# Exponentials by tile in an attention stage, and a regrouped front in a selective-scan stage

**Profiler page.** One profiled execution on the slowest core, in us unless ns is written; L12 is line 12 of the kernel. 1 busy time (PEld: TensorE's weight loads), 2 busy tenths in 40 slices (PEclk: granted clock), 3 DMA queues, 4 the chain that ended last, 5 costly groups with the idle time before them and its releaser, 6 DMA issues. The chain is left out here.

```text
span 6777.4 us, 91490 instructions
## 1 busy us (share of the span) xinstructions
PE 5814.1 (86%) x24940; PEld 1859.7 (27%) x24940; DVE 5406.2 (80%) x6675; ACT 3991.0 (59%) x4755; POOL 4800.1 (71%) x3312
## 2 busy tenths in 40 slices
PE   5999998999999999999999998577878787878768
PEld 2222222222222222222222222222323232323235
DVE  7777777777777777777777775599999999999986
ACT  3666665666666666666666666355555555555533
POOL 3888877888877888877888887066666666666651
PEclk8999999999999999999999999799888888888899
DMA  1000000000000000000000000133333333333321
GB/s 54 0 1 1 0 1 1 0 1 1 0 1 1 0 1 0 0 1 0 0 1 0 0 1 7 35 127 123 125 125 124 123 122 123 125 125 124 125 79 50
DMA packets 80620, 293.21 MB, mean 43 GB/s; under 512 B 6741, under 2 KB 8704, under 8 KB 79872
## 3 DMA queue, kind: packets, MB, share of 16 engines
q1 hardware_dynamic: 78988, 289.68, 12.5%
q10 hardware_dynamic: 1396, 0.70, 0.0%
HBM read 279.87 MB, written 10.49 MB: 43 GB/s over the span
## 5 line engine op out<-in xcount | busy, mean ns | idle before, releaser
L371 POOL TENSOR_TENSOR prob_sums<-prob_sums,probs 128x512 f32<-128x512 f32 x2560 | 3255.9, 1272 | 627.5 <-ACT probs L508 456.6
L399 DVE TENSOR_REDUCE block_max<-ring 128x1 f32<-128x512 f32 x4096 | 2602.6, 685 | 678.6 <-PE ring L548 671.3
L508 ACT ACTIVATE probs<-scores,qk_scale 128x1024 f32<-128x1024 f32 x2048 | 2204.8, 1111 | 1319.2 <-PE scores L570 1214.1
L1177 POOL TENSOR_TENSOR l_state_c<-l_state,l_bc_rows 128x1024 f32<-128x1024 f32 x512 | 1205.9, 2355 | 843.9 <-DVE l_state L1148 843.9
L548 PE MATMUL ring<-k_stack,q_stack 96*128 96x512 f16 x4096 | 1572.0, 390 | 158.3 <-DVE k_stack L410 115.9
L584 PE MATMUL out_acc<-probs,v_tiles 128*32 128x512 f32 x8192 | 1497.1, 609 | 84.1 <-POOL prob_sums L371 78.9
L570 PE MATMUL scores<-q_stack,k_stack 98*128 (+1 forms) x4096 | 1410.7, 385 | 37.5 <-DVE xn_batch L452 9.2
L965 PE MATMUL l_y_acc<-l_state_c,l_ident 128*128 128x512 f32 x2048 | 1090.4, 669 | 298.8 <-POOL l_state_c L1177 298.3
L585 PE MATMUL out_acc<-probs,ones_sq 128*1 128x512 f32 x2560 | 1315.0, 595 | 0.0
L1148 DVE TENSOR_TENSOR_SCAN l_state<-l_decay,l_h_in 128x1024 f32<-128x1024 f32 x512 | 1169.4, 2284 | 20.4 <-ACT l_decay L1062 8.0
L1062 ACT ACTIVATE l_decay<-l_delta,l_A 128x504 f32<-128x504 f32 x1024 | 661.1, 704 | 482.4 <-DVE l_state L1148 478.7
(11 more groups left out here) (219 smaller groups left out, 3871.4 us busy)
## 6 DMA issues: line engine op xcount, KB each, us to landing
l_bc_rows<-l_bc_dram SPq DMA_DIRECT2D x256, 1024.0 KB, 5.2
x_all<-in_x SPq DMA_DIRECT2D x4, 2048.0 KB, 15.0
out<-out_tile SPq DMA_DIRECT2D x32, 256.0 KB, 2.0
l_bc_dram<-l_bc_rank SPq DMA_DIRECT2D x32, 64.0 KB, 1.6
conv_wt<-in_l_wt SPq DMA_DIRECT2D x1, 576.0 KB, 4.4
conv_wr<-in_l_wr SPq DMA_DIRECT2D x1, 576.0 KB, 4.8
qk_w<-in_qk_w ACTq DMA_DIRECT2D x1, 256.0 KB
l_w_in<-in_l_w_in SPq DMA_DIRECT2D x1, 256.0 KB
```

Of the source, the lines that this page charges most:

```text
L371: nc.gpsimd.tensor_tensor(PA[:, q, :], src(0) if i == 0 else PA[:, q, :], src(e), ALU.add).then_inc(sum_done, 1)
L399: nc.vector.reduce_max(M8[:, n % DT, n // DT:n // DT + 1], bank, AX.X).then_inc(free, 1)
L508: nc.scalar.activation(P[:, j % NP, :, :], S[:, 2 * (j % 2):2 * (j % 2) + 2, :], ACT.Exp, scale=t.qk_scale[:, 1:2]).then_inc(exp_done, 1)
L1177: nc.gpsimd.tensor_tensor(HC[:, v % RING], HS[:, v % RING], rows, ALU.mult).then_inc(hc_done, 1)
```

**Starting point.**

| what | value |
|---|---|
| median of 3 runs | 6782.48 us (6773.97 to 6786.59) |
| profiled execution | 6779.3 us, span 6777.4 us |
| PE / DVE / ACT / POOL busy | 86% / 80% / 59% / 71% |
| 170 to 4420 us (attention): PE, DVE, ACT, POOL busy of 4250 us | 3869.14, 3202.26, 2714.22, 3389.28 |
| 4700 to 6600 us (scan, mostly): the same of 1900 us | 1486.64, 1706.91, 997.63, 1152.64 |
| one GpSimd product of 128x1024 in the scan stage | 2355 ns, 512 of them |

**Reference program.**

```python
# layer 0, 4 heads of 32 channels, computed here over the 4096 pixels of an image
xn = group_norm(x)
q, k, v = split(einsum('oc,bchw->bohw', qkv_w, xn) + qkv_b)
attn = softmax(einsum('bhcd,bhce->bhde', q, k) * C ** -0.5, axis=-1)
out = einsum('oc,bchw->bohw', proj_w, einsum('bhde,bhce->bhcd', attn, v)) + proj_b + xn
...
# layer 2, windows of 8x8 tokens, d_in 256, d_state 16
tn = layernorm(t)
xi, z = split(tn @ W_in + b_in)
xc = silu(conv4(xi) + conv_b)
dr, Bm, Cm = split(xc @ W_x)
delta = softplus(dr @ dt_w + dt_b)
# for each token: h = exp(delta * A) * h + (delta * xc) * B ;  y = sum_n h * C
y = (y + xc * D) * silu(z)
out = y @ W_out + b_out + x
```

**Modification.** In the attention every score tile has its own semaphore count: TensorE asks for one free bank at a time, ScalarE takes the exponential of one 128x512 tile at a time, and GpSimd and the value matmuls wait for tiles, not for pairs.

In the scan stage the front is spread over two chunks. Its head (`lead`: centre, variance, norm, convolutions) is now for the chunk after next and stands at units 8 to 13, with the convolutions behind the sums of units 10 and 11; the rest (`front`) is for the next chunk. The z matmuls stand ahead of TensorE's wait for the gate, and the output projection follows the silu of z. Softplus and the product with x are no longer formed in PSUM by VectorE: ScalarE makes |d|, relu(d), exp(-|d|), 1+e, its rest and the logarithm, GpSimd does two subtractions, an addition and the product with x, and ScalarE copies that product to PSUM after the last `l_h_in` of the chunk. `delta` has two buffers; `x_sq` and `rstd` share one.

```diff
@@ attention, GpSimd
-                        if i == 0 or e // 2 != SUMMED[i] // 2:
-                            pool.wait_ge(exp_done, ex.value(e // 2 + 1))
+                        pool.wait_ge(exp_done, ex.value(e + 1))
@@ attention, ScalarE
-                        act.wait_ge(b_mm, bm.next())
-                        nc.scalar.activation(P[:, j % NP, :, :], S[:, 2 * (j % 2):2 * (j % 2) + 2, :], ACT.Exp,
-                                             scale=t.qk_scale[:, 1:2]).then_inc(exp_done, 1)
+                        for k in range(2):
+                            act.wait_ge(b_mm, bm.next())
+                            nc.scalar.activation(P[:, j % NP, k, :], S[:, 2 * (j % 2) + k, :], ACT.Exp,
+                                                 scale=t.qk_scale[:, 1:2]).then_inc(exp_done, 1)
@@ attention, TensorE
             def pair_scores(h, c, j, i):
-                if i == 0:
-                    pe.wait_ge(exp_done, exf.next())
+                pe.wait_ge(exp_done, exf.next())
                 e = 2 * j + i
                 m = nc.tensor.matmul(S[:, 2 * (j % 2) + i, :], ...)
-                if i == 1:
-                    m.then_inc(b_mm, 1)
+                m.then_inc(b_mm, 1)
...
-                pe.wait_ge(exp_done, ex.value((e + 1 if final else e + 2) // 2 + 1 - ago * PAIRS))
+                pe.wait_ge(exp_done, ex.value((e + 1 if final else e + 2) + 1 - ago * ET))
@@ scan, TensorE (as it stands after)
+            def lead(n, v, busy):
+                if v == 8:
+                    if busy:
+                        pe.wait_ge(dp_read, dpr.next())
                     nc.tensor.matmul(PF[:, 1, :], centre[:], X[:, cols(n)], start=True, stop=True).then_inc(cen_mm, 1)
+                if v == 9:
                     pe.wait_ge(squared, sq.next())
                     nc.tensor.matmul(PF[:, 0, :], avg[:], XSQ[:], start=True, stop=True).then_inc(var_mm, 1)
+                if v == 12:
                     pe.wait_ge(normed, nrm.next())
                     convolve(1)
+                if v == 13:
+                    convolve(0)
+            def front(q, v, back):
+                if v == 5: ...   # B, C and the rank, after the residual add
+                if v == 6: ...   # delta's projection
+            def z_project():
+                for h in (1, 0):
+                    pe.wait_ge(xc_done, xc.next())
+                    nc.tensor.matmul(PF[:, h, :], w_in[:, DI + h * 128:DI + (h + 1) * 128], tokens, start=True, stop=True).then_inc(z_mm, 1)
...
                     if v == 2:
+                        if more:
+                            z_project()
                         if back:
                             pe.wait_ge(gated, gt.next())
...
+                    if v == 3:
+                        if more:
+                            zs.n += DH
+                        if back:
+                            pe.wait_ge(zs_done, zs.value())
+                            project_out()
                     if v >= 2:
                         accumulate(v - 2)
...
-                    if v == 3 and back:
-                        if more:
-                            pe.wait_ge(var_ln, vln.value(1))
-                        project_out()
                     if more:
-                        front(i + 1, 1 - q, v, True)
+                        front(1 - q, v, back)
+                    if more2:
+                        lead(i + 2, v, True)
@@ scan, ScalarE
+                if v == 8:
                     act.wait_ge(dp_mm, dpm.next())
                     nc.scalar.activation(EX[:], PF[:], ACT.Abs).then_inc(abs_done, 1)
+                    nc.scalar.activation(RL[:], PF[:], ACT.Relu).then_inc(dp_read, 1)
...
-                    nc.scalar.copy(DEL[:], PF[:]).then_inc(del_copied, 1)
+                if v == UNITS - 1:
+                    act.wait_ge(dx_done, dxd.next())
                     if busy:
+                        hbd.n += UNITS
+                        act.wait_ge(hb_done, hbd.value())
+                    nc.scalar.copy(DTX[:], REST[:]).then_inc(dtx_done, 1)
@@ scan, VectorE
-                    if v == 2 and back:
-                        gate(1 - q)
-                    if v == 3 and more:
+                    if v == 12 and more2:
                         normalise()
-                    if v == 4 and back:
-                        residual(i - 1)
-                    if v == 13 and more:
-                        softplus()
...
                     nc.vector.tensor_tensor_scan(flat(HS[:, v % RING]), flat(DA[:, v % RING]), flat(HB[:]), 0.0, ALU.mult, ALU.add).then_inc(scanned, 1)
-                    if v == UNITS - 1 and more:
-                        delta_x(1 - q)
+                    if v == 1 and back:
+                        gate(1 - q)
+                    if v == 4 and back:
+                        residual(i - 1)
@@ scan, GpSimd
+            def softplus(v, q):
+                if v == 8:
+                    pool.wait_ge(less_done, lsd.next())
+                    nc.gpsimd.tensor_tensor(REST[:], REST[:], EX[:], ALU.subtract).then_inc(rest_step, 1)
+                if v == 10:
+                    pool.wait_ge(ln_done, lnd.next())
+                    nc.gpsimd.tensor_tensor(DEL[:, q], DEL[:, q], RL[:], ALU.add).then_inc(rest_step, 1)
+                if v == 11:
+                    rst.n += 2
+                    pool.wait_ge(rest_step, rst.value())
+                    nc.gpsimd.tensor_tensor(DEL[:, q], DEL[:, q], REST[:], ALU.subtract).then_inc(del_done, 1)
+                if v == 12:
+                    pool.wait_ge(del_done, dld.next())
+                    nc.gpsimd.tensor_tensor(REST[:], DEL[:, q], XC[:, q], ALU.mult).then_inc(dx_done, 1)
```

More of the change, by code:

```diff
@@ L372, in chunk @@
                         sm.n += 1
-                    ex.n += PAIRS
+                    ex.n += ET
                     pv.n += SLOTS
-                heads(pool, chunk, lambda h: [(ex, PAIRS), (pv, SLOTS), (sm, ADDS)])
-            batches(pool, batch, [(ex, PAIRS * CHUNKS), (pv, SLOTS * CHUNKS), (sm, ADDS * CHUNKS)])
+                heads(pool, chunk, lambda h: [(ex, ET), (pv, SLOTS), (sm, ADDS)])
+            batches(pool, batch, [(ex, ET * CHUNKS), (pv, SLOTS * CHUNKS), (sm, ADDS * CHUNKS)])
         @block.vector
         def _(dve):
-            for s, k in ((ring_free[0], 1), (ring_free[1], 1), (ring_free[2], 1), (exp_done, 2), (pv_done, 2 * SLOTS), (sum_done, ADDS), (o_copied, 1), (primed, 1)):
+            for s, k in ((ring_free[0], 1), (ring_free[1], 1), (ring_free[2], 1), (exp_done, 4), (pv_done, 2 * SLOTS), (sum_done, ADDS), (o_copied, 1), (primed, 1)):
                 nc.vector.memset(M4[:, 0:1], 0.0).then_inc(s, k)
@@ L518, in chunk @@
                     sm.n += ADDS
-                heads(act, chunk, lambda h: rc.per([lays[h, 1, more]]) + [(bm, PAIRS), (pv, SLOTS), (sm, ADDS), (lns, 1)])
+                heads(act, chunk, lambda h: rc.per([lays[h, 1, more]]) + [(bm, ET), (pv, SLOTS), (sm, ADDS), (lns, 1)])
                 copy_sums()
@@ L640, in chunk @@
                     rc.advance(lay)
-                    ex.n += PAIRS
+                    ex.n += ET
                     sm.n += ADDS
-                heads(pe, chunk, lambda h: rc.per([lays[h, 1, more]]) + [(mc, 1), (mrd, 1), (exf, PAIRS), (ex, PAIRS), (sm, ADDS), (oc, 1)])
+                heads(pe, chunk, lambda h: rc.per([lays[h, 1, more]]) + [(mc, 1), (mrd, 1), (exf, ET), (ex, ET), (sm, ADDS), (oc, 1)])
                 for k in range(SLOTS - sum(len(x) for x in slot_late.values()), SLOTS):
@@ L888, in mamba @@
         cv_mm, xc_done, z_mm, zs_done, bc_mm, bc_copied, dp_mm = (sem(n) for n in ("cv_mm", "xc_done", "z_mm", "zs_done", "bc_mm", "bc_copied", "dp_mm"))
-        abs_done, exp_done, plus_done, ln_done, rest_step, delta_step, del_copied, dtx_done = (sem(n) for n in
-            ("abs_done", "exp_done", "plus_done", "ln_done", "rest_step", "delta_step", "del_copied", "dtx_done"))
+        abs_done, dp_read, exp_done, plus_done, less_done, ln_done, rest_step, del_done, dx_done, dtx_done = (sem(n) for n in
+            ("abs_done", "dp_read", "exp_done", "plus_done", "less_done", "ln_done", "rest_step", "del_done", "dx_done", "dtx_done"))
         bc_stored, bc_loaded = sem("bc_stored"), [sem(f"bc_loaded{i}") for i in range(RING)]
@@ L896, in chunks @@
         def chunks(eng, step, per_chunk):
[L898 to L902, removed]
+            step(0, 0, False, True, True)
+            with counted_loop(eng, (NCH - 4) // 2, *[(t, 2 * k) for t, k in per_chunk]) as turn:
+                step(turn * 2 + 1, 1, True, True, True)
+                step(turn * 2 + 2, 0, True, True, True)
+            step(NCH - 3, 1, True, True, True)
+            step(NCH - 2, 0, True, True, False)
+            step(NCH - 1, 1, True, False, False)
         cols = lambda n: bass.ds(n * CH, CH)
@@ L922, in _ @@
         def _(pe):
-            dtx, sq, vln, nrm, ad, xc, zs, bcc = (Tally() for _ in range(8))
```

(138 more changed lines are left out.)

39 lines of the change are left out of this document (18 added, 21 removed).

**Estimate beforehand.** The prediction took VectorE's queue to set the scan's pace and ScalarE's extra attention time to vanish mostly in idle time. From 6782 us it took 235 us (scan) and 30 us (attention): 6517 us, range 6425 to 6630.

**After the run.** New time over old: 0.9457, so faster.

The changed kernel takes 6409.52 us (median, 6408.69 to 6412.06) against 6779.11 us; the ratio is 0.9457, 95% interval 0.9445 to 0.9469. It is 370 us faster; the forecast was 6517 us.

A forecast was written before the change was run, and what follows sets the result against it.

The forecast's parts named there:

- the attention's gain: Attention, 128 rounds of 16 score pairs: exponentials cut in two and tiles released earlier were counted as -30 us.
- the losses expected in the scan: Scan: GpSimd's four added operations would bring back about 35 us as waits at the gate and a longer prologue.
- The main cause, the scan: Scan: work and waits leaving VectorE's queue, 8.7 us a chunk, would save 269 us over 31 chunks, net 235 us.
- the residual add's wait for the output projection: Scan, VectorE: this wait, 86.9 us in 28 chunks (3.10 each), should end because the projection would be done.
- ScalarE's extra time: Attention: two exponentials of 512 columns for one of 1024 add 470 us, most of it vanishing in ScalarE's idle time.
- one wait of TensorE: Attention: the wait behind the split of the stacks, 85.8 us in 92 waits, should shrink by up to 0.4 us a round.
- The strongest case against: Attention: ScalarE's exponentials run back to back while TensorE waits, all 470 us land on the path, 7017 us; slower 0.04.

**Why the prediction was wrong, and where it was right.**

The forecast was 6517 us with a range from 6425; measured were 6409.5 us. The direction and the larger term held, and the time came out 107 us lower. Two terms failed: the attention's gain, by 70 us, because GpSimd's wait for the score tiles was put at nothing, and the losses expected in the scan, with which its gain was put at 235 us where 271 came out.

**The main cause, the scan: -271 us.** The forecast said that VectorE's queue sets the pace of the scan and that the change takes 8.67 us a chunk out of it (two softplus operations and the product with x, the wait for GpSimd's rest of the logarithm, the residual add's wait for the output projection): 269 us over 31 chunks. This held. After the change VectorE has its two operations a unit, the gate, the norm and the residual add left, and nearly no idle time; the stage went from 2223.5 to 1952.3 us. From one residual add to the next it took 67.71 us before and 58.98 us after on average, 8.72 us less a chunk. That VectorE is the pace was tested by giving it three useless products a chunk: they lasted 5.1 us together, 0.7 us of new waits came with them, and the scan took 175 us longer, 5.5 us a chunk. TensorE's mean granted clock in the stage rose as well (0.88 to 0.95 of full speed). The operations and the wait for GpSimd left VectorE's queue with the code that was moved; the residual add waited for TensorE, and no run shows whether that wait would have ended without the higher clock.

**The losses that did not come: 35 us forecast, 6 us found.** This step said that GpSimd, with four more operations of 2.36 us a chunk, would be late for the gate, and that the prologue would grow. The prologue did: the first product of the scan starts 42.7 us after the first front matmul instead of 36.5 us. The waits at the gate did not come: VectorE idles 0.0 us ahead of it in 29 chunks. The profile before had the numbers for this: a GpSimd product takes 2.355 us and a unit of VectorE 1.228 + 2.284 = 3.51 us, so GpSimd wins back 1.16 us a unit, and four buffers let it lag meanwhile. As an estimate from these numbers, with one added operation each at units 8, 10, 11 and 12, its lag peaks near 3.6 us and is nearly gone at unit 15, while the gate comes after unit 1 of the next chunk. In one chunk of the trace GpSimd has caught up at 5246.6 us and the gate starts at 5250.8 us. The term was a guess, and should have been worked out unit by unit.

**The attention: 30 us forecast, 100 us found (95 us with the attention's part put alone into the kernel before).** The step priced ScalarE's extra time and one wait of TensorE, the one behind the split of the next head's stacks, which stands in ScalarE's queue behind a pair of exponentials. This wait was priced rightly: the first exponential now starts before the second score tile is there, the pair is done 1.24 us after its second score matmul starts instead of 1.52 us, and the wait fell from 115.9 to 81.7 us over the run, 34 us. ScalarE's extra time was put too high without harm. The forecast took 470 us from two lengths of 0.670 us; two exponentials of 0.689 us overlap and take 1.26 us instead of 1.11, ScalarE's busy time for them rose by 289 us (2204.8 to 2494.1), and it went into ScalarE's idle time.

The step that failed is what the forecast left out: GpSimd, which adds up 22 tiles a round in 21 additions of 1.27 us and was priced nowhere. Its additions take the same 3.4 ms in every kernel, and it idled 554.2 us for exponentials before and 449.6 us after. Two things shorten that idle time: a tile finished sooner, and a tile that may be added before its partner is done. With the early start kept but all consumers waiting for pairs, 30 of the 100 us remained, the size of the forecast. Among the three consumers that wait for single tiles, only GpSimd counts: with its wait alone put back to pairs the kernel took 6476.3 us, 67 us more than the changed kernel, and with its wait alone by tile and the other two by pair 6410.5 us, as fast as the change with all three. The early start is needed as well: with tiles handed on singly but both exponentials started only when the pair of scores was complete, 41 us of the gain remained by the medians (6468.8 us; 47 us in the profiled execution). TensorE shows the effect of GpSimd's release as its wait for the last sum of a round, 78.9 us before and 30.6 us after.

**What stays open.** TensorE's booked idle time in front of the ring's scores, the value matmuls and the scores fell by 74.5 us in all (158.3 + 84.1 + 37.5 to 124.6 + 37.9 + 42.9), so 26 of the 100 us lie in time that the profile books as busy TensorE. No run shows which of the scan's rearrangements (z ahead of the gate, the convolutions behind the sums, the residual add one scan later) ended the residual add's wait, or whether TensorE's higher clock had a share in it.

**The strongest case against** was that ScalarE's extra time, forecast at 470 us, would land on the path. It did not: ScalarE still idled 731 us in 3000 us of the attention after the change, and the attention became shorter.

The Trainium skill ("ScalarE: Activation LUTs", What ACT_TABLE_LOAD costs) gives an activation 186 ns plus 0.833 ns an element, and some 93 ns for a pointer operand; as an estimate from that page 512 columns with a scale held in a column take 706 ns. The trace agrees within 3%: 689 ns, and 1111 ns for 1024, where the same sum gives 1132.

**What to carry to other kernels.**

Before pricing a producer that is cut in two, list every consumer of its output and look for one with a long serial chain of work that idles for it. Here the finer release paid at that consumer alone (67 us), and the other two could have kept the coarse one. An idle time that shrinks with the stage is no proof; a run that gives the finer release to one consumer only is. In a stage with one engine at the pace, each operation and wait in its queue can be added up from the rows, and an operation moved to a slower engine is free as long as that engine wins back its lag before the next point that needs it. Put a number on that lag unit by unit instead of taking off a round sum for it.

**What the runs showed of the hardware.**

An operation of VectorE can cost more beside a busy GpSimd, and slow GpSimd in turn. In the run that gave VectorE three useless products a chunk, each product read `xc` from SBUF with both operands. VectorE, then GpSimd, in that run (start us, length us):

```profile
5258.45 1.97 DVE L1159 TENSOR_TENSOR l_y_gated<-l_xc 128x1024 f32<-128x1024 f32 x1
...
5264.01 2.00 DVE L1159 TENSOR_TENSOR l_y_gated<-l_xc 128x1024 f32<-128x1024 f32 x1
...
5269.60 1.20 DVE L1159 TENSOR_TENSOR l_y_gated<-l_xc 128x1024 f32<-128x1024 f32 x1
```

```profile
5256.97 2.37 POOL L1193 TENSOR_TENSOR l_state_c<-l_state,l_bc_rows 128x1024 f32<-128x1024 f32 x1
5259.30 3.34 POOL L1186 TENSOR_TENSOR l_log_rest<-l_delta,l_xc 128x1024 f32<-128x1024 f32 x1
5262.59 5.62 POOL L1193 TENSOR_TENSOR l_state_c<-l_state,l_bc_rows 128x1024 f32<-128x1024 f32 x2
5269.77 3.24 POOL L1193 TENSOR_TENSOR l_state_c<-l_state,l_bc_rows 128x1024 f32<-128x1024 f32 x1 [1.55 <-DVE l_state L1152]
```

The product takes 1.20 us where it starts ahead of GpSimd's operation (5269.60) and about 2.0 us where one is running (5258.45, 5264.01); GpSimd's operations beside it grow from 2.36 to 3.2 or 3.3 us. The first product ends 1.08 us after GpSimd's running operation does (5259.34 to 5260.42). The kernel's own operations show none of this, `l_h_in` 1.23 us and `l_state_c` 2.36 us side by side throughout: `l_h_in`, on VectorE, reads one operand from SBUF and the other from PSUM.

The Trainium skill ("SBUF — State Buffer", Who interferes with whom) says that a VectorE instruction with two SBUF inputs contends with a GpSimd instruction that reads SBUF, since its second input comes through a read interface that both share. The trace agrees, with 2.0 against 1.20 us on VectorE and 3.3 against 2.36 us on GpSimd.
